# Graph network on one core: where the one-hot matrices of two passes are made, and VectorE's order in the edge pass

### What does this kernel compute?

```python
# layer 0: attention over edges
out_i = softplus(concat([h[src], edge_attr]) @ W).reshape(-1, HEADS, DIM)
out_j = softplus(concat([h[dst], edge_attr]) @ W).reshape(-1, HEADS, DIM)
alpha = softplus((concat([out_i, out_j]) * att).sum(-1))
...
# layer 2, twice: one matrix per relation, then mean over incoming edges
hw = einsum('nd,rdh->nrh', h, W)
agg = segment_sum(hw[src, rel], dst, num_segments=n)
agg = relu(agg / maximum(deg, 1.0)[:, None])
```

### Which lines change?

In the edge pass the two one-hots with nodes on partitions, oh_dstT and oh_loT, are no longer made by VectorE with one comparison each, but by ScalarE with two passes each: the square of (digit minus partition number), then Relu(1 - square). The digits get a semaphore and a load order of their own. VectorE's instructions are reordered: the products and the head sums (dot) of a pair are issued apart, with ranks, the copy of the edge ends, and pick put between them, and the ranks are split one, three and four instead of four and four. In the relation sums the one-hot of a group moves from VectorE (one comparison of 128x1024) to ScalarE (eight squares of 128x128 and one Relu of 128x1024), which may run two groups ahead of TensorE.

```diff
+            sp.sem_inc(digits_free, 2)
 
             def load_group(w0, q):
+                sp.wait_ge(digits_free, 1).then_inc(digits_free, -1)
+                for row, flat in ((drow, net.loc_d), (lrow, net.low_d)):
+                    sp.dma_start(row[q][:, :], flat[bass.ds(w0 * P, GP)].partition_broadcast(P)
+                                 ).then_inc(digits_loaded[q], 16)
                 sp.wait_ge(ids_free, 1).then_inc(ids_free, -1)
-                for row, flat in ((drow, net.loc_d), (lrow, net.low_d), (srow, net.src_d)):
-                    sp.dma_start(row[q][:, :], flat[bass.ds(w0 * P, GP)].partition_broadcast(P)
-                                 ).then_inc(ids_loaded[q], 16)
+                sp.dma_start(srow[q][:, :], net.src_d[bass.ds(w0 * P, GP)].partition_broadcast(P)
+                             ).then_inc(srow_loaded[q], 16)
                 sp.wait_ge(tiles_listed, 1).then_inc(tiles_listed, -1)
...
+            def node_hot(out, digits):
+                s.activation(out, digits, ACT.Square, bias=minus_part[:, 0:1]).then_inc(apart, 1)
+                s.wait_ge(apart, 1).then_inc(apart, -1)
+                return s.activation(out, out, ACT.Relu, bias=1.0, scale=-1.0)
+
+            def dst_hot(q):
+                s.wait_ge(digits_loaded[q], 32).then_inc(digits_loaded[q], -32)
+                node_hot(oh_dstT[q][:, :], drow[q][:, :]).then_inc(dst_onehot, 1)
+
+            def low_hot(q):
+                last = node_hot(oh_loT[q][:, :], lrow[q][:, :])
+                s.sem_inc(digits_free, 1)
+                last.then_inc(lowT_onehot, 1)
...
             turn(0)
+            s.wait_ge(negated, 1)
+            dst_hot(0)
+            low_hot(0)
             with Loop(nc, s, GROUPS) as it:
...
                     pe.wait_ge(src_onehots, 1).then_inc(src_onehots, -1)
+                    pe.wait_ge(lowT_onehot, 1).then_inc(lowT_onehot, -1)
                     pe.wait_ge(at_free, 1).then_inc(at_free, -1)
...
-            def dst_hot(q):
-                v.wait_ge(ids_loaded[q], 48).then_inc(ids_loaded[q], -48)
-                v.tensor_scalar(oh_dstT[q][:, :], drow[q][:, :], net.part[:, 0:1], None,
-                                ALU.is_equal).then_inc(dst_onehot, 1)
-
             def src_hots(w0, q):
                 v.tensor_copy(src_g[q][:, :], net.ends[:, bass.ds(w0, G), 0])
                 v.tensor_tensor(oh_lo[q][:, :, :], values[:, :, :],
                                 net.lo_b[:, bass.ds(w0, G)].unsqueeze(1).to_broadcast([P, P, G]), ALU.is_equal)
                 v.tensor_tensor(oh_hi[q][:, :, :], values[:, 0:NB, :],
-                                net.hi_b[:, bass.ds(w0, G)].unsqueeze(1).to_broadcast([P, NB, G]), ALU.is_equal)
-                v.tensor_scalar(oh_loT[q][:, :], lrow[q][:, :], net.part[:, 0:1], None,
+                                net.hi_b[:, bass.ds(w0, G)].unsqueeze(1).to_broadcast([P, NB, G]),
                                 ALU.is_equal).then_inc(src_onehots, 1)
 
-            def ranks(q, half):
-                for j in range(half * HALF, (half + 1) * HALF):
+            def ranks(q, tiles):
+                for j in tiles:
                     ins = v.scalar_tensor_tensor(
                         junk_r[:, j, :], srow[q][:, j * P:(j + 1) * P], src_g[q][:, j:j + 1],
...
                 v.scalar_tensor_tensor(prod[:, :, 0:OUTJ], soft[p % 2][:, :, 0:OUTJ], LINEAR, z[p % 2][:, :, 0:OUTJ],
-                                       ALU.min, ALU.max).then_inc(out_made, 1)
+                                       ALU.min, ALU.max).then_inc(out_i_made, 1)
                 if scattered_before is not None:
                     v.wait_ge(scattered[q], scattered_before)
                 v.scalar_tensor_tensor(rows[q][:, tiles, 0:OUTJ], soft[p % 2][:, :, OUTJ:WIDE], LINEAR,
-                                       z[p % 2][:, :, OUTJ:WIDE], ALU.min, ALU.max).then_inc(out_made, 1)
-                v.wait_ge(out_made, 2).then_inc(out_made, -2)
+                                       z[p % 2][:, :, OUTJ:WIDE], ALU.min, ALU.max).then_inc(out_j_made, 1)
+                v.wait_ge(out_i_made, 1).then_inc(out_i_made, -1)
+                v.tensor_tensor(prod[:, :, 0:OUTJ], prod[:, :, 0:OUTJ], att[:, 0:1, :].to_broadcast([P, 2, OUTJ]),
+                                ALU.mult)
+                v.wait_ge(out_j_made, 1).then_inc(out_j_made, -1)
                 v.sem_inc(z_free, 1)
-                v.tensor_tensor(prod[:, :, 0:OUTJ], prod[:, :, 0:OUTJ], att[:, 0:1, :].to_broadcast([P, 2, OUTJ]),
-                                ALU.mult).then_inc(multiplied, 1)
                 v.tensor_tensor(prod[:, :, OUTJ:WIDE], rows[q][:, tiles, 0:OUTJ],
                                 att[:, 1:2, :].to_broadcast([P, 2, OUTJ]), ALU.mult).then_inc(multiplied, 1)
-                v.wait_ge(multiplied, 2).then_inc(multiplied, -2)
-                v.tensor_reduce(dots[:, tiles, :].rearrange("p t h -> p (t h)"),
+
+            def dot(p):
+                v.wait_ge(multiplied, 1).then_inc(multiplied, -1)
+                v.tensor_reduce(dots[:, 2 * p:2 * p + 2, :].rearrange("p t h -> p (t h)"),
                                 prod[:, :, :].rearrange("p t (h d) -> p (t h) d", d=D), AX.X,
                                 ALU.add).then_inc(dotted, 1)
...
-            dst_hot(0)
             src_hots(0, 0)
             v.wait_ge(weights_loaded, 16 * 4)
             with Loop(nc, v, GROUPS) as it:
                 for q in TWO:
                     w0 = (it * 2 + q) * G
                     outs(q, 0, it * (16 * G) + (16 * G if q else 16))
-                    ranks(q, 0)
+                    v.wait_ge(srow_loaded[q], 16).then_inc(srow_loaded[q], -16)
+                    ranks(q, (0,))
+                    dot(0)
+                    ranks(q, (1, 2, 3))
                     outs(q, 1)
-                    dst_hot(1 - q)
+                    v.tensor_copy(rows[q][:, :, OUTJ + HEADS:OUTJ + HEADS + 2], net.ends[:, bass.ds(w0, G), :])
+                    dot(1)
                     src_hots(w0 + G, 1 - q)
                     outs(q, 2)
                     v.wait_ge(at_ready, 1).then_inc(at_ready, -1)
                     v.tensor_tensor(pick[:, :, :], oh_hi[q][:, :, :].rearrange("p b g -> p g b"), at_hi[:, :, :],
                                     ALU.mult).then_inc(picked, 1)
+                    dot(2)
                     v.wait_ge(picked, 1).then_inc(picked, -1)
                     v.sem_inc(at_free, 1)
                     v.tensor_reduce(base[:, :], pick[:, :, :], AX.X, ALU.add).then_inc(based, 1)
-                    ranks(q, 1).then_inc(ranked, 1)
+                    ranks(q, (4, 5, 6, 7)).then_inc(ranked, 1)
+                    outs(q, 3)
                     v.wait_ge(ranked, 1).then_inc(ranked, -1)
                     v.sem_inc(ids_free, 1)
                     v.wait_ge(based, 1).then_inc(based, -1)
                     v.tensor_tensor(place[q][:, :], rank[:, :], base[:, :], ALU.add)
-                    v.tensor_copy(rows[q][:, :, OUTJ + HEADS:OUTJ + HEADS + 2], net.ends[:, bass.ds(w0, G), :])
-                    outs(q, 3)
+                    dot(3)
                     v.wait_ge(dotted, 1)
...
+            @block.scalar
+            def _(s):
+                def one_hots(w0, q):
+                    s.wait_ge(oh_free, 1).then_inc(oh_free, -1)
+                    s.copy(loc[q][:, :], net.dloc[:, bass.ds(w0, G)]).then_inc(placed, 1)
+                    s.wait_ge(placed, 1).then_inc(placed, -1)
+                    for n in range(G):
+                        ins = s.activation(far[q][:, n, :], net.iota[:, :], ACT.Square, bias=loc[q][:, n:n + 1],
+                                           scale=-1.0)
+                    ins.then_inc(squared, 1)
+                    s.wait_ge(squared, 1).then_inc(squared, -1)
+                    s.activation(oh[q][:, :, :], far[q][:, :, :], ACT.Relu, bias=1.0, scale=-1.0).then_inc(onehot, 1)
+
+                s.sem_inc(oh_free, 2)
+                with Loop(nc, s, GROUPS // 2) as it:
+                    for q in TWO:
+                        one_hots((it * 2 + q) * G, q)
+                s.wait_ge(oh_free, 2).then_inc(oh_free, -2)
+
             @block.vector
             def _(v):
-                def one_hots(w0, q):
-                    v.tensor_tensor(oh[q][:, :, :], net.iota[:, None, :].to_broadcast([P, G, P]),
-                                    net.dloc[:, bass.ds(w0, G)].unsqueeze(2).to_broadcast([P, G, P]),
-                                    ALU.is_equal).then_inc(onehot, 1)
-
...
                 def add(r, i):
                     q = r % 2
                     v.wait_ge(summed, 1).then_inc(summed, -1)
                     v.sem_inc(got_free, 1)
+                    v.sem_inc(oh_free, 1)
                     add_items(net, v, acc, blk[i][:, r * G:(r + 1) * G], added, lambda j: ps[q][:, j, 0:wide], wide)
                     v.sem_inc(ps_free, 1)
...
-                one_hots(0, 0)
                 with Loop(nc, v, TRIPS // 2) as it:
```

(21 more changed lines are left out.)

### Where does the old version spend its time?

The page is one execution under the profiler, slowest core; times in us unless marked ns, Lnnn a source line. Parts: engine busy times, 40 slices in busy tenths (PEclk is TensorE's granted clock), DMA queues, the critical chain, the costliest instruction groups (busy, mean ns, idle before and its releaser), DMA issues. The chain is left out here.

```text
span 17633.5 us, 154885 instructions
## 1 busy us (share of the span) xinstructions
PE 7552.7 (43%) x27414; PEld 5119.8 (29%) x27414; DVE 7360.4 (42%) x15655; ACT 3414.8 (19%) x7069; POOL 8307.5 (47%) x8196
## 2 busy tenths in 40 slices
PE   4555555555555555200014542942323242323267
PEld 3333333333333333100014530332222232222223
DVE  5566666666666666451115750022222222222211
ACT  0233333333333333201015640010000010000010
POOL 0445444444444444287771025046666546666600
PEclk9777777777777777655555656965555565555578
DMA  1333333333333333701114542731111131111136
GB/s 24 90 101 105 103 101 102 101 105 101 101 101 100 103 99 104 63 8 33 25 35 148 183 134 91 267 105 22 22 22 22 21 105 22 23 22 22 21 141 220
DMA packets 1037353, 1462.78 MB, mean 83 GB/s; under 512 B 518414, under 2 KB 733934, under 8 KB 1011937
## 3 DMA queue, kind: packets, MB, share of 16 engines
q1 hardware_dynamic: 651986, 1075.95, 19.9%
q0 software_dynamic: 284800, 382.51, 9.3%
q10 hardware_dynamic: 100368, 2.41, 0.7%
HBM read 946.06 MB, written 512.36 MB: 83 GB/s over the span
## 5 line engine op out<-in xcount | busy, mean ns | idle before, releaser
L1522 POOL DMA_INDIRECT l2s_got<-rel_d,l2s_idx x3232 | 3244.7, 1004 | 2591.3 <-POOLq L1519 1619.7
L793 POOL DMA_INDIRECT rows_d<-edge_rows,edge_place x1624 | 1658.8, 1021 | 2981.6 <-POOLq L791 2524.5
L1548 PE MATMUL l2s_ps<-l2s_got,l2s_oh 128*128 128x65 f32 (+1 forms) x6464 | 1473.2, 421 | 3484.2 <-PEq L1546 2052.6
L873 PE MATMUL edge_z<-edge_w,edge_feats 128*128 128x512 f32 x3232 | 2160.4, 757 | 1191.0 <-issue 592.1
L1548 PEld LDWEIGHTS l2s_ps<-l2s_got,l2s_oh 128*128 128x128 f32 x6464 | 1408.9, 330 | 3549.7 <-issue 3549.7
L1223 DVE TENSOR_TENSOR net_acc<-net_acc,l2s_ps 128x65 f32 (+1 forms) x3232 | 716.7, 222 | 2977.3 <-issue 2228.7
L1241 POOL DMA_INDIRECT count_d<-all_list_val,all_list_idx x1568 | 1690.1, 1078 | 567.9 <-issue 475.6
L785 POOL DMA_INDIRECT edge_gath<-h_d,edge_idx x1624 | 1649.7, 1016 | 501.3 <-issue 494.5
L1354 PE MATMUL at_ps<-at_msg,at_oh 128*128 128x128 f32 x3520 | 765.7, 406 | 1977.2 <-PEq L1350 612.5
L886 PE MATMUL edge_at<-edge_upto,edge_oh_loT 128*128 128x50 f32 x3232 | 664.4, 291 | 1903.2 <-PEq L885 1076.2
L950 DVE SCALAR_TENSOR_TENSOR edge_prod<-edge_soft,edge_z 128x512 f32<-128x512 f32 x808 | 554.1, 686 | 1971.1 <-DVEq L949 1619.2
(11 more groups left out here) (364 smaller groups left out, 9587.1 us busy)
## 6 DMA issues: line engine op xcount, KB each, us to landing
at_rows<-rows_d SPq DMA_DIRECT2D x444, 528.0 KB
count_d<-edge_zero SPq DMA_DIRECT2D x202, 994.0 KB
l1s_cnt<-count_d SPq DMA_DIRECT2D x49, 1600.0 KB, 6.4
l3s_cnt<-count_d SPq DMA_DIRECT2D x49, 1600.0 KB, 6.4
rel_d<-l2t_out SPq DMA_DIRECT2D x100, 768.0 KB, 3.3
l1s_cnt<-count_d SPq DMA_DIRECT2D x49, 1536.0 KB, 6.1
l3s_cnt<-count_d SPq DMA_DIRECT2D x49, 1536.0 KB, 6.0
edge_drow<-loc_d SPq DMA_DIRECT2D x203, 256.0 KB
```

Source lines behind the costliest of these rows:

```text
L793: pool.indirect_dma_start(out=net.rows_d, out_offset=bass.IndirectOffsetOnAxis(ap=place[q][:, j:j + 1], axis=0), in_=rows[q][:, j, :], in_ ...
L873: pe.matmul(z[p % 2][:, t, :], feats[q][:, j * P:(j + 1) * P], w[:, :], start=True, stop=False, skip_group_check=True)
L1522: pool.indirect_dma_start(out=got[r][:, j, 0:cols], out_offset=None, in_=table, in_offset=bass.IndirectOffsetOnAxis(ap=idx[i][:, k:k + 1], ...
L1548: ins = pe.matmul(ps[q][:, j, 0:wide], oh[q][:, j, :], got[r][:, j, 0:wide], start=True, stop=True)
```

### How fast was the old version?

| | |
|---|---|
| time, median of three | 17634.19 us (17604.67 to 17675.15) |
| the profiled execution | 17635.02 us |
| its span | 17633.5 us |
| busy: TensorE, VectorE, ScalarE, GpSimd | 43%, 42%, 19%, 47% |
| indirect copies of the edge pass, gather and scatter | 1649.7 us and 1658.8 us busy |
| indirect copies of the relation sums | 3244.7 us busy |
| granted clock of TensorE, whole span | 0.654 |

### Faster or slower?

The kernel now needs 3.3% more time.

The changed kernel takes 18231.97 us, the median of 8 runs, and the kernel before 17644.6 us on the same chip: a ratio of 1.033, with a 95% interval of 1.031 to 1.035. It was forecast faster and is slower. The profiled execution has a span of 18251.0 us, 617.5 us more than before, and the same granted clock (0.652 and 0.654), so the clock is not where the time went.

A forecast was written before the change was run, and what follows sets the result against it. It took GpSimd's copies and buffer waits to bound the relation sums, and the chain TensorE, ScalarE, VectorE the edge pass. 17634 - 430 + 40 gave about 17245 us, between 16850 and 17680.

The forecast's parts named there:

- The step that failed in the edge pass: Edge pass: ScalarE's added 4.2 us per group mostly hidden in its idle time; net +0.2 us over 202 groups, +40 us.
- VectorE's gain: Edge pass, per group: VectorE loses two one-hots of 0.74 us each and some short waits inside its products.
- ScalarE's delay: Edge pass, per group: the destination one-hot delays a running-count save that TensorE waits for, perhaps by 1 us.
- The rival that was named: Half of ScalarE's 4.2 us adds in 202 edge-pass groups (+425 us), relation sums give 50 us: 18010 us; slower chance 0.17.
- The step that failed in the relation sums: Relation sums: moving VectorE's one-hot, 3.1 us per group, to ScalarE frees buffers sooner; 60 per cent of the gap, -430 us.
- GpSimd's waiting: Relation sums: GpSimd waits some 735 us, 1.8 us per group of eight, for buffers VectorE frees in program order.
- that slow issue: Relation sums: VectorE's slow issue between adds stays, so only 60 per cent of the gap was counted as closing.

### Why was the prediction wrong?

**The main cause.** The time was lost in the edge pass (+576 of +618 us), because the change ended a rhythm of long and short groups. GpSimd issues a batch of sixteen indirect copies per group, some 20.5 us, as soon as VectorE has finished the rows of the group before. While it does, TensorE's signal that a pair of tiles is done reaches ScalarE late: in the changed kernel the Exp of the third pair of tiles began 18.3 us (median) after the batch's start, in the group looked at 13.35 us after ScalarE was free and 13.51 us after its products were recorded as done. The fourth pair's Exp came behind the batch's end in every one of 148 groups, 7.2 us behind it. Then 9.0 us more pass until VectorE's rows are ready and the next batch starts. So a group takes 20.5 + 7.2 + 9.0 = 36.7 us (35.6 to 36.9 us from the tenth to the ninetieth percentile). In the kernel before, 80 of 161 groups got the third pair's Exp in within 6 us of the batch's start, and those took 26.7 us; the others took 39.8 us. The mean was 33.4 us per group, now it is 36.2 us.

That batch and tail follow one another was shown by taking work from GpSimd: with half the feature gathers left out, the batch was 5.2 us shorter, the group 5.0 us shorter (36.4 to 31.4 us, means over 1000 to 6500 us) and the kernel took 17225.65 us (0.978 of before, 0.976 to 0.980), while GpSimd still waited 16 us in each group. That each half of the change ends the short groups by itself, and that no added work is needed for it, was shown by doing one without the other. With VectorE's new order and no one-hot on ScalarE in the edge pass the kernel took 18008.37 us (1.020, 1.017 to 1.023); with ScalarE's one-hots and VectorE's old order 18184.44 us (1.032, 1.029 to 1.035); with both 18231.97 us (1.033). The digits' load order alone cost nothing (0.996 of before, on another chip). In the edge pass the halves cost 358 and 545 us (7100.1 and 7287.1 against 6742.6 us) and together 576: what one has ended, the other cannot end again.

How each half does it is read from the traces and not shown. VectorE's order shortens the tail, from the fourth Exp to the next batch: 11.2 us in the long groups of before, 9.6 us with the order alone, 9.0 us with the full change, a gain in itself. The reading is that the long tail of a long group had let the next group's first pairs run ahead, so that they came early against the next batch (the third pair 4.8 us after its start, median of the short groups); with a shorter tail they come later (11.9 us, median, with the order alone). ScalarE's one-hots lengthen the way to the fourth pair: with the old VectorE order the third pair's Exp still came within 6 us in 106 of 149 groups, and the fourth never before the batch was over.

**The step that failed in the edge pass.** The prediction said that ScalarE's idle time would hide most of its four added passes, and that VectorE's gain and ScalarE's delay would nearly cancel: +0.2 us per group, +40 us in all. Measured was +2.8 us per group, +576 us. The price of the passes was well sized: Square 1.13 us and Relu 1.06 us, 4.4 us per group against 4.2 us forecast. That they stand where ScalarE waits is also true: with the destination one-hot moved behind the Exp that follows it, the kernel took 18256.68 us, no better than where it stood. What was wrong was to read one group as the typical one and to add differences to it. The one group that the prediction was worked out from had a GpSimd wait of 11.40 us; five groups in a row around 4100 us had 4.42, 16.98, 7.17, 18.01 and 5.38 us. The waits of a few groups in a row would have shown a kernel with two kinds of group, whose mean hangs on how many are short. The rival that was named, ScalarE's idle time as part of the ordered chain with +425 us, had the direction and three quarters of the size of the loss in the edge pass, and its time of 18010 us was nearest, but by luck and not by the reason: VectorE's order alone, without any of ScalarE's work, cost 358 us in the edge pass (7100.1 against 6742.6 us).

**The step that failed in the relation sums.** The prediction said that VectorE's one-hot (495 us busy, 772 us idle ahead of it) lay on the path by which buffers come free, and that giving it to ScalarE would close 60% of GpSimd's waiting (735 us), -430 us. Measured was +47 us. VectorE did give the work up, and ScalarE did it in time. But the idle time of VectorE ahead of its adds that the profile puts down to "issue" grew from 2228.7 to 3783.9 us, and all its idle time ahead of them from 2977.3 to 4271.5 us: 1294 us more, as much as was freed (495 + 772 us). Most of it lies between the adds of one group, where it went from 2481 to 3560 us. The adds of one group show it, in VectorE's timeline of the changed kernel:

```profile
15602.37 0.22 DVE L1252 TENSOR_TENSOR net_acc<-net_acc,l2s_ps 128x64 f32 x1 [0.30 <-issue]
...
15604.33 0.22 DVE L1252 TENSOR_TENSOR net_acc<-net_acc,l2s_ps 128x64 f32 x1 [1.73 <-issue]
...
15607.21 0.22 DVE L1252 TENSOR_TENSOR net_acc<-net_acc,l2s_ps 128x64 f32 x1 [2.66 <-issue]
...
15610.08 0.22 DVE L1252 TENSOR_TENSOR net_acc<-net_acc,l2s_ps 128x64 f32 x1 [2.65 <-issue]
...
15613.60 0.22 DVE L1252 TENSOR_TENSOR net_acc<-net_acc,l2s_ps 128x64 f32 x1 [3.29 <-issue]
```

An add of 0.22 us follows the one before after 0.30 us at best, and after 1.7 to 3.3 us once GpSimd's gathers run without a break: the instructions between two adds, which compute the place of the next sum, take 0.70 us each where they otherwise take 0.04 us. That the freed time only let the adds fall more squarely on the gathers is a reading of these numbers and not shown by a run. The prediction had seen that slow issue and allowed 40% for it as a fixed amount; it is no fixed amount. With the adds at fixed places, no list and no addresses, the relation sums took 4909.4 us, 238 us less than with them. So the addresses are a part of the bound and not all of it: in that kernel, too, the first add began 8.85 us after its products were recorded as done, while GpSimd issued copies for the first 3.9 us of it. What holds that signal was not settled.

**What stays open.** The runs show that TensorE's signal is late while GpSimd issues indirect copies, and that a batch 5.2 us shorter makes the group 5.0 us shorter. The lateness is not ScalarE's: in the 78 long waits for which the changed kernel's trace has the update of the semaphore, it stands some 21 ns before ScalarE goes on. Whether TensorE ends its products late or only signals late, and through what part of the chip, they do not show. Taking the plain transfers of the zero fill out of the edge pass did not bring the short groups back (none of 152 groups had the fourth Exp inside the batch), so those alone are not the cause. The Trainium skill, "SBUF — State Buffer", section "SBUF: two separate sides", says that on the engines' side only the port pair shared by VectorE and GpSimd is contended, and that TensorE and ScalarE never wait for another engine there. The 13.35 us that ScalarE stood idle behind products recorded as done show that such a rule cannot be read as "GpSimd's copies cost the other engines nothing"; whether a port has any part in it, no run here shows.

### What carries over to other kernels?

Before you price a change in a loop over engines that run in program order, print the wait of one engine at the same place in five or more turns. If the waits alternate, the kernel lives on a rhythm, and any shift of when engines meet, even one that makes a tail 2 us shorter, can cost more than the work it moves. Where an engine issues a long batch of indirect copies and idles behind it, do not read the idle time as slack: leave a part of the batch out once and see whether the loop shortens by as much.

### What did the runs show of the hardware that was not expected?

- Address and move instructions of other engines slow down while GpSimd issues indirect copies. In the relation sums of the changed kernel, 1459 of 5391 of VectorE's that began within 1.5 us of a copy's start took over 0.5 us (median 0.70, the others 0.04), and none of the 510 that began over 4 us after one (before: 1233 of 6392, and 13 of 1136). Of SyncE's in the edge pass, 803 of 1147 that began within 1.5 us of a gather's start were so slow, and none of 2020 that began over 4 us after any indirect copy. It is not every engine: of ScalarE's in the relation sums none of 2010 was slow, of TensorE's in the edge pass none of 3718, and of VectorE's next to the scatters of the edge pass none of 2497. The Trainium skill, "Runtime: NRT & Kernel Launch", section "Instruction fetch mechanics", says that a taken branch out of the fetched window stalls for the fetch. Of VectorE's 1647 slow ones in the relation sums 1349 began over 15 us after its last branch, so that rule alone does not account for them.
- TensorE's signal that its products are done comes late in such a batch: in the group shown ScalarE waited 13.35 us for it, although the granted clock (0.652 over the span) is that of the kernel before.
- One comparison of 128x1024 on VectorE (0.74 us in the edge pass) costs ScalarE 2.19 us as Square (1.13 us) and Relu (1.06 us), three times as long. That was the size forecast, and it did not decide the case.
